# Frequency-gate block and Mamba-type sequence block: the sequence half rewritten with new engine orders and with the roots on ScalarE

### What does this kernel compute?

```python
u = _layernorm(z, ln1_w, ln1_b)
zxbcdt = u @ in_proj_w.T                      # gate z 256, x 256, B 64, C 64, dt 8 heads
xc = silu(causal depthwise conv of 4 taps over x, B, C, + conv_b)
dt = softplus(dt + dt_bias);  A = -exp(A_log)
h_t = h_{t-1} * exp(dt_t * A) + dt_t * x_t (x) B_t;   y_t = h_t . C_t
y = y + D * x;  yg = y * silu(z_gate)
yn = yg * rsqrt(mean(yg**2) + 1e-5) * ssm_norm_w
z = z + _wn_linear(yn @ out_proj_w.T, ff)
h = _layernorm(z, ln2_w, ln2_b)
return z + _wn_linear(gelu(_wn_linear(h, fc1)), fc2)
```

### What was edited?

The second half is rewritten; the first half stays. A step now holds pieces of up to seven quads (t to t-6), and every engine has a new order of pieces.

- TensorE: the products of the decays contract over 32 rows, each group of rows of the array serving one image row, instead of 128; dt is made transposed by four 32-column products, and one transpose turns it back; the sums of squares are products with 8 columns of ones instead of 128; the bias and scale of the second LayerNorm and its centring are folded into the weights of fc1.
- VectorE: the skip is one addition of a ready `xd` per pair of rows instead of two multiply-adds; the 128x1024 right operand `rz` goes to GpSimd; two 128x128 operations (`left`, `right_rows`) are added; the bias of dt and the variance leave.
- GpSimd: the power instructions, the left operand and one centring leave; `right` and the products `direct0`, `direct1` come in.
- ScalarE: adds the bias of dt and three roots, each an Ln and an Exp over 128x4; B and C share one Silu (C is then moved by DMA). Its three hand-written table loads are gone.

```diff
-    head, last = 6, 4
+HEAD, LAST, AHEAD = 8, 6, 0
...
-                for half in range(2):
-                    pe.matmul(four(ps[:, D_BANK[g] + half, :]), l4[:, g, :], rz[:, 4 * half:4 * half + 4, :],
-                              start=True, stop=False)
+                for half in range(2):
+                    for g, bank in ((2, 6), (3, 4)):
+                        rows = slice(32 * g, 32 * g + 32)
+                        pe.matmul(four(ps[:, bank + half, :]), l4[rows, :], rz[rows, 4 * half:4 * half + 4, :], start=True, stop=False)
...
-                pool.tensor_tensor(ry[:, :], rsv[:, :], mhalf[:, :], ALU.pow).then_inc(ry_p, 1)
...
+            def log_y(x):
+                act.wait_ge(sums_done, x.n + 1)
+                act.activation(ry[:, :], ps[:, 4, 0:32:8], ACT.Ln, bias=eps[:, 0:1]).then_inc(log_y_done, 1)
...
+            def root_y(x):
+                act.wait_ge(log_y_done, x.n + 1)
+                act.activation(ry[:, :], ry[:, :], ACT.Exp, scale=-0.5).then_inc(root_y_done, 1)
...
-                    act.preload_act_table(ACT.Silu)
...
-                    act.preload_act_table_set("natural_log_exp_and_others")
...
-                    act.preload_act_table(ACT.Gelu)
```

More of the change, by code:

```diff
@@ L809, in looped @@
         return lambda k: Step(m * 2 + (s - k), m + (s - k) // 2, (s - k) % 2)
-    for t in range(-1, head):
+    for t in range(-AHEAD, HEAD):
         body(fixed(t))
-    with engine.Fori(head // 2, steps // 2 - 1) as m:
+    with engine.Fori(HEAD // 2, steps // 2 - 1) as m:
         for s in range(2):
             body(looped(m, s))
-    for t in range(steps - 2, steps + last + 1):
+    for t in range(steps - 2, steps + LAST + 1):
         body(fixed(t))
@@ L924, in sequence_block @@
[L924 to L932, removed]
@@ new lines, in sequence_block @@
+        mix1_done, sums_done, product_out_done, ffn1_done, ffn2_done, affine_u_done, newest0_done, second0_done = (
+            sem(n) for n in ("mix1", "sums", "product_out", "ffn1", "ffn2", "affine_u", "newest0", "second0"))
+        newest1_done, second1_done, newest2_done, second2_done, silu_x0_done, silu_z0_done, squares0_done, silu_x1_done = (
+            sem(n) for n in ("newest1", "second1", "newest2", "second2", "silu_x0", "silu_z0", "squares0", "silu_x1"))
+        silu_z1_done, squares1_done, silu_bc_done, bias_dt_done, absolute_done, exp_dt_done, log_dt_done, exps0_done = (
+            sem(n) for n in ("silu_z1", "squares1", "silu_bc", "bias_dt", "absolute", "exp_dt", "log_dt", "exps0"))
@@ new lines, in sequence_block @@
+        exps1_done, exps2_done, exps3_done, copy_h_done, gelu_done, stats_in_done, moments_in_done, log_in_done = (
+            sem(n) for n in ("exps1", "exps2", "exps3", "copy_h", "gelu", "stats_in", "moments_in", "log_in"))
+        root_in_done, stats_mid_done, moments_mid_done, log_mid_done, root_mid_done, log_y_done, root_y_done, third0_done = (
+            sem(n) for n in ("root_in", "stats_mid", "moments_mid", "log_mid", "root_mid", "log_y", "root_y", "third0"))
+        oldest0_done, third1_done, oldest1_done, third2_done, oldest2_done, one_more_done, rounding_done, positive_done = (
+            sem(n) for n in ("oldest0", "third1", "oldest1", "third2", "oldest2", "one_more", "rounding", "positive"))
@@ L942, in sequence_block, with four_rows @@
+        right_done, direct0_done, add_squares0_done, direct1_done, add_squares1_done, add_ffb_done, add_fc2b_done = (
+            sem(n) for n in ("right", "direct0", "add_squares0", "direct1", "add_squares1", "add_ffb", "add_fc2b"))
         rows = z1.rearrange("b h w c -> (b h) w c")
+        def four_rows(sp, n):
+            return rows[ds(sp.snap(n * 4), 4)].rearrange("r w c -> w r c")
         block = ctx.enter_context(nc.Block())
@@ L947, in _, with copy_c, load_in, load_res @@
         def _(sp):
[L948 to L952, removed]
             def store(x):
-                at, done = sp.snap(x.n), sp.snap(x.n + 1)
-                sp.wait_ge(fin_d, done)
+                sp.wait_ge(finish_done, x.n + 1)
+                at = sp.snap(x.n)
                 sp.dma_start(out[ds(at, 1)].rearrange("o w n -> w (o n)"),
                              outb[:, x.s].rearrange("p g n -> p (g n)")).then_inc(out_done[x.s], 16)
-            def body(at):
[L961 to L967, removed]
+            def copy_c(x):
+                sp.wait_ge(silu_bc_done, x.n + 1)
+                sp.dma_start(cmat[:, x.s], bc[64:P, x.s]).then_inc(c_in[x.s], 16)
+            def load_in(x):
+                sp.dma_start(zin[:, x.s], four_rows(sp, x.n)).then_inc(zin_in[x.s], 16)
+            def load_res(x):
+                held(sp.wait_ge, add_ffb_done, x.n - 1, QUADS)
+                sp.dma_start(zres[:, x.s], four_rows(sp, x.n)).then_inc(zres_in[x.s], 16)
+            def body(at):
+                at0, at2, at6 = at(0), at(2), at(6)
+                if at6:
+                    store(at6)
+                if at2:
+                    copy_c(at2)
+                if at0:
+                    load_in(at0)
+                if at2:
+                    load_res(at2)
             pipeline(sp, QUADS, body)
@@ new lines, in add_squares1 @@
+            def add_squares1(x):
+                pool.tensor_tensor(sqs[:, 2:4, :], sq[:, 1, :, 0, :], sq[:, 1, :, 1, :],
+                                   ALU.add).then_inc(add_squares1_done, 1)
+            def body(at):
+                at0, at1, at2, at3, at4, at6 = at(0), at(1), at(2), at(3), at(4), at(6)
+                if at3:
+                    right(at3)
+                if at6:
+                    norm_h(at6)
+                    add_fc2b(at6)
+                if at2:
+                    add_second1(at2)
+                    add_second2(at2)
+                if at1:
+                    norm_u(at1)
+                if at3:
+                    direct1(at3)
+                if at2:
+                    add_second0(at2)
+                if at4:
+                    add_squares0(at4)
+                    add_ffb(at4)
+                if at3:
+                    direct0(at3)
+                if at0:
+                    center_u(at0)
+                if at4:
+                    add_squares1(at4)
@@ L1159, in mix, with turn_dt, mix1 @@
+            def turn_dt(x):
+                pe.wait_ge(bias_dt_done, x.n + 1)
+                pe.transpose(ps[:, 5, 0:P], vt[:, :], ident[:, :]).then_inc(turn_dt_done, 1)
+            def mix1(x):
+                pe.wait_ge(exps1_done, x.n + 1)
+                pe.wait_ge(weigh2_done, x.n + 1)
+                for g in (2, 3):
                     at = (g % 2) * DINNER
@@ L1167, in sums @@
-            def sums(x):
-                for pair in range(2):
-                    pe.wait_ge(sqs_p[pair], x.n + 1)
-                held(pe.wait_ge, conv_d[2], x.n * 2 + 4, 2 * QUADS)
-                for g in range(4):
-                    mm = pe.matmul(ps[:, SS, g * P:(g + 1) * P], sqs[:, g, :], ones[:, :], start=True, stop=True)
-                mm.then_inc(ss_mm, 1)
-            def project_out(x):
-                for pair in range(2):
-                    pe.wait_ge(gate_d[pair], x.n + 1)
+                mm.then_inc(mix1_done, 1)
@@ new lines, in product_out, with ffn1, mix0 @@
+                        mm = pe.matmul(ps[:, 2, g * P:(g + 1) * P], ygt[:, x.s, g, j, :], wc[:, j, :], start=(j == 0), stop=(j == 1))
+                mm.then_inc(product_out_done, 1)
+            def ffn1(x):
+                pe.wait_ge(copy_h_done, x.n + 1)
+                pe.matmul(ps[:, 4, :], wt1[:, :], ht[:, :], start=True, stop=True).then_inc(ffn1_done, 1)
+            def mix0(x):
+                pe.wait_ge(weigh1_done, x.n + 1)
+                for g in (0, 1):
+                    at = (g % 2) * DINNER
+                    for h in range(HEADS):
+                        j, low = h // 4, HEADDIM * (h % 4)
+                        mm = pe.matmul(ps[low:low + HEADDIM, 0, at + j * P:at + (j + 1) * P],
+                                       dtx[:, 0, at + HEADDIM * h:at + HEADDIM * (h + 1)],
+                                       mmat[:, g, h * P:(h + 1) * P], start=True, stop=True)
+                mm.then_inc(mix0_done, 1)
@@ new lines, in turn_x0, with cumulate @@
+            def turn_x0(x):
+                pe.wait_ge(silu_x0_done, x.n + 1)
+                held(pe.wait_ge, log_y_done, x.n - 1, QUADS)
+                for k in range(4):
+                    mm = pe.transpose(ps[:, 4, k * P:(k + 1) * P], xs[:, x.s, k % 2, 0 + k // 2, :], ident[:, :])
+                mm.then_inc(turn_x0_done, 1)
+            def cumulate(x):
+                pe.wait_ge(exponent_done, x.n + 1)
+                held(pe.wait_ge, gate0_done, x.n - 1, QUADS)
+                pe.matmul(ps[:, 0, 0:P], dta[:, x.s].rearrange("p g r n -> p (g r n)"), tri[:, :], start=True, stop=True).then_inc(cumulate_done, 1)
@@ new lines, in turn_u, with turn_x1 @@
+            def turn_u(x):
+                pe.wait_ge(norm_u_done, x.n + 1)
```

(291 more changed lines are left out.)

757 lines of the change are left out of this document (271 added, 486 removed).

### What did one profiled run look like?

One profiled execution on the slowest core, in us unless ns is written; L12 is line 12 of the kernel. 1 busy time (PEld: TensorE's weight loads), 2 busy tenths in 40 slices (PEclk: granted clock), 3 DMA queues, 4 the chain that ended last, 5 costly groups with the idle time before them and its releaser, 6 DMA issues. The chain is left out here.

```text
span 3972.4 us, 94689 instructions
## 1 busy us (share of the span) xinstructions
PE 3684.1 (93%) x32455; PEld 2735.4 (69%) x32455; DVE 3559.2 (90%) x8912; ACT 3155.2 (79%) x4936; POOL 2735.7 (69%) x2769
## 2 busy tenths in 40 slices
PE   6988988888898959999999999999999999999998
PEld 4788588768858846666666666666666666666665
DVE  6878778787877859999999999999999999999997
ACT  4445735654573549999999999999999999999997
POOL 4068118605820657888888888888888888888886
PEclk9999999999999979999999999999999999999999
DMA  2033013202300321111111111111111111111110
GB/s 99 13 118 118 12 50 134 75 12 102 128 17 25 101 72 38 40 40 40 40 45 40 42 40 40 40 41 43 42 40 40 40 40 45 40 42 40 40 40 27
DMA packets 202731, 206.18 MB, mean 52 GB/s; under 512 B 14384, under 2 KB 149296, under 8 KB 198448
## 3 DMA queue, kind: packets, MB, share of 16 engines
q1 hardware_dynamic: 202544, 203.70, 15.5%
HBM read 136.55 MB, written 67.11 MB: 51 GB/s over the span
## 5 line engine op out<-in xcount | busy, mean ns | idle before, releaser
L1461 DVE TENSOR_TENSOR g_mmat<-g_emat,g_ps 128x1024 f32<-128x1024 f32 x512 | 624.9, 1221 | 2.5 <-ACT g_emat L1302 2.5
L1302 ACT ACTIVATE g_emat<-g_ps 128x1024 f32<-128x1024 f32 x512 | 496.6, 1022 | 87.5 <-PE g_ps L1148 86.0
L1404 DVE SCALAR_TENSOR_TENSOR g_acc<-g_ps,g_conv_w,g_acc 128x504 f32<-128x504 f32 (+1 forms) x768 | 563.3, 733 | 1.4 <-ACT g_tap L1270 1.4
L990 POOL TENSOR_TENSOR g_acc<-g_acc,g_tap 128x508 f32<-128x508 f32 x384 | 488.7, 1273 | 16.7 <-DVE g_acc L1404 4.4
L1145 PE MATMUL g_ps<-g_rz,g_l 128*128 128x512 f32 x1024 | 393.4, 465 | 0.5 <-ACT g_emat L1302 0.5
L251 PE MATMUL f_ps<-f_s_hi,f_wf_hi 128*128 128x256 f32 x1152 | 362.6, 315 | 4.9 <-DVE f_s_lo L536 4.9
L468 ACT ACTIVATE f_s_hi<-f_ps 128x384 fp32r<-128x384 f32 x256 | 125.9, 492 | 278.2 <-PE f_ps L239 273.4
L715 POOL MEMSET f_s_hi<- 128x192 f32 x4 | 1.0, 258 | 477.8 <-PE f_ps L371 477.8
L252 PE MATMUL f_ps<-f_s_lo,f_wf_hi 128*128 128x256 f32 x1152 | 328.1, 285 | 0.0
L253 PE MATMUL f_ps<-f_s_hi,f_wf_lo 128*128 128x256 f32 x1152 | 327.8, 285 | 0.0
L1102 PE MATMUL g_ps<-g_ut,g_wz 128*128 128x512 f32 x512 | 271.0, 611 | 43.5 <-DVE g_ygt L1477 43.5
(11 more groups left out here) (196 smaller groups left out, 12342.1 us busy)
## 6 DMA issues: line engine op xcount, KB each, us to landing
f_xt<-in_x_cols SPq DMA_DIRECT2D x32, 1024.0 KB, 4.9
f_xres<-in_x SPq DMA_DIRECT2D x128, 256.0 KB, 2.9
z<-f_zout SPq DMA_DIRECT2D x128, 256.0 KB, 2.0
g_zin<-z SPq DMA_DIRECT2D x128, 256.0 KB, 2.8
g_zres<-z SPq DMA_DIRECT2D x128, 256.0 KB, 2.9
out<-g_outb SPq DMA_DIRECT2D x128, 256.0 KB, 2.0
f_wf_raw<-in_w_f SPq DMA_DIRECT2D x1, 576.0 KB, 7.0
g_wx<-in_in_proj_t SPq DMA_DIRECT2D x1, 192.0 KB, 2.5
```

The source lines that it names most:

```text
L990: pool.tensor_tensor(acc[:, j, :, 1:], acc[:, j, :, 1:], tap1[:, j, :, 0:P - 1], ALU.add).then_inc(add_p[j], 1)
L1302: act.activation(emat[:, g, :].rearrange("p (b n) -> p b n", b=2), ps[:, D_BANK[g]:D_BANK[g] + 2, :], ACT.Exp).then_inc(e_a[g], 1)
L1404: dve.scalar_tensor_tensor(out=acc[:, j, :, k:], in0=four(ps[:, bank, :])[:, :, 0:P - k], scalar=conv_w[:, j, 3 - k:4 - k], in1=acc[:, j, ...
L1461: dve.tensor_tensor(mmat[:, g, :].rearrange("p (h n) -> p h n", h=HEADS), emat[:, g, :].rearrange("p (h n) -> p h n", h=HEADS), ps[:, CB, ...
```

### What were the times without the change?

| what | value |
|---|---|
| time, median of 3 runs | 3969.29 us (3967.73 to 3969.79) |
| the profiled execution, span | 3972.4 us |
| TensorE matmul busy over the span | 3684.1 us (93%) |
| VectorE busy | 3559.2 us (90%) |
| ScalarE busy | 3155.2 us (79%) |
| GpSimd busy | 2735.7 us (69%) |
| sequence half | about 1490 us to the end |

### What happened to the run time?

New time over old: 1.296, so slower.

The changed kernel takes 5144.1 us (median of 4 runs, 5143.1 to 5145.17) against 3968.8 us: a ratio of 1.296, 95% interval 1.294 to 1.298, 1,175 us slower.

The account below looks back on a forecast made before the run. ScalarE was taken to bound the step: 15.4 + 11.5 + 0.4 = 27.3 us against 19.4. 128 steps by 7.9 us are 1,011 us, plus 50 for filling and draining; 3,969 + 1,011 + 50 gives about 5,030 us, range 4,880 to 5,180.

Parts of the forecast that it names:

- The step that carried the forecast: ScalarE in the steady sequence half: automatic placement gives nine table loads a step instead of three, 11.5 us instead of 3.85.
- ScalarE's other work: ScalarE's work per step besides table loads: 14.7 us before, about 15.4 after losing one Silu and gaining dt's bias and roots.
- lost overlaps: On ScalarE, each of the six new loads ends an overlap with its neighbour, some 0.4 us a step together.
- The waits: In the steady step, ScalarE sets the 27.3 us and the other engines wait for it; no wait of its own counted.
- Filling and draining: At the ends of the sequence half's pipeline: the deeper pipeline adds about 50 us.
- VectorE gets a shorter list: VectorE per step: loses the 128x1024 right operand and some small pieces, so it does not set the end; no size given.
- TensorE's list: TensorE per step: shorter, with half or less of the decay products, so it does not set the end.
- The way to the other side: ScalarE's loads: one set serves Ln and Exp, three loads, about 19.2 us a step, about 3,930 us; chance of faster 0.09.

### Why was the prediction right, and where its terms were off?

**The main cause: table loads.** The step that carried the forecast was that, with no load named by hand, the sets loaded for Exp and for Ln would not serve each other, and that the new order of pieces would take nine loads a step instead of three. The trace of the changed kernel has these nine, at the nine places that the forecast named, 1.283 us each and 11.55 us in a step. With one hand-named load of the set that holds both functions put back, the kernel took 4334.8 instead of 5144.1 us: 809 of the 1,175 us lost, 69%. With the same load taken out of the kernel before, that one rose by 132 us. One load cost 1.03 us a step there and 1.05 here. In ScalarE's step of the changed kernel the six further loads are 7.70 of the 9.14 us added; taking them away gave back 809/128 = 6.32, because VectorE, with 20.4 us of work a step, then set the time.

The evidence lay in the trace of before, where the Exp of the set-up took a load (at 1458.93 us) and the first Ln after it another (at 1482.16 us), with none between. The Trainium skill says under "Table sets: the hidden batching unit" (ScalarE: Activation LUTs) that Ln then Exp is one load with `natural_log_exp_and_others`; the run with that set named by hand agrees: three loads a step. On "ScalarE activation tables: per-element evaluation and per-set limits", section "Table sets in the compiler and the runtime", the Trainium skill says that the compiler's back end places the loads, in each block by "greedy longest run". Such a choice would have picked one set for neighbouring Ln and Exp pieces; the nine loads in the trace differ, so the measurement decides. Which program placed them here, no run shows. Under "What ACT_TABLE_LOAD costs" (ScalarE: Activation LUTs) the Trainium skill puts a switch at 1.28 us plus a drain, 2.66 us together. Here a load starts 0.02 us after the piece ahead has ended and the piece behind starts 0.01 us after the load, 1.31 us in all: the load agrees, the drain does not show.

**ScalarE's other work: 0.6 us too large.** It was put at 15.4 us a step plus 0.4 for lost overlaps; it measured 15.18 us in all.

**The waits: the term that was too small.** The prediction had ScalarE never waiting, "with the other engines waiting for it", and 27.3 us a step. It measured 28.41 us. The difference is a wait of 1.41 us for the transposes of h and 0.27 us of small gaps, less what was too much in the other work. The wait goes with TensorE's clock, as the timeline of the engines and the windows around it show:

```profile
3409.21 0.66 PE L1101 MATMUL g_ps<-g_ut,g_wdt 128*32 128x128 f32 x8 [2.60 <-ACT g_emat L1408]
...
3412.49 1.93 PE L1122 MATMUL g_ps<-g_mmat,g_dtx 128*32 128x128 f32 x32
...
3414.35 1.11 PE L1131 MATMUL g_ps<-g_ident,g_hn 128*128 128x128 f32 x4
...
3415.50 0.60 ACT L1325 ACTIVATE g_ht<-g_ps 128x512 f32<-128x512 f32 x1 [1.41 <-PE g_ps L1131]
```

```profile
3409.20:3412.10 2.90, 2.48 (x17) 2.00 (x17) 2.90 (x4) 2.87 (x6) 1.86 (x2) 0.50 0.00 0
3412.10:3415.30 3.20, 3.20 (x38) 2.48 (x39) 1.13 (x3) 1.99 (x5) 0.41 (x1) 0.50 0.00 0
...
3418.30:3429.00 10.70, 7.30 (x67) 4.58 (x66) 9.84 (x21) 10.58 (x17) 7.79 (x8) 1.00 0.16 47
```

TensorE's granted clock is 0.97 from 3405.0 to 3409.2 us. Within that time it stands 2.60 us waiting for the late exponentials, then works at a granted clock of 0.50 (1.2 GHz) until about 3415 us. The 32 products at L1122 take 1.93 us; their twins at L1150 take 1.08 us at full clock in the same step. The transposes take 1.11 us, where the same form takes 0.60 (L1174). That is 1.4 us, the length of the wait. With the copy of h moved 2.2 us later in ScalarE's order the kernel gained 135 us, so the wait did cost time. With three loads a step instead of nine the wait fell to 0.06 us. So the loads cost time twice: once on ScalarE, once through the wait. That the pause of 2.60 us brought the clock down is read from the trace and not tested; a pause of 2.34 us later in the same step (L1167) was not followed by a fall.

**Filling and draining: too large.** 50 us were allowed for the deeper pipeline; 5 us are left once 128 steps by 9.14 us are taken out. The step of the kernel before was taken as 19.4 us and is 19.27, which adds 17 us over 128 steps.

**How near it came was partly luck.** Over 128 steps the wait that was left out is 180 us. The other work put too high (0.62 us a step, 79 us) and the filling (45 us) hid much of that; without these two the forecast would have been 4,906 us.

**"VectorE gets a shorter list": wrong.** The step counted what leaves (the 128x1024 operand and small pieces) and priced nothing that comes in. Two pieces came in, and operands moved from PSUM to SBUF, and pieces of 0.2 to 0.28 us became 0.6 to 1.06. VectorE went from 18.8 to 20.4 us a step. Under nine loads that is hidden. With one hand-named load for Exp and Ln it is not: 4334.8 us. Moving two of the small tiles back to PSUM took 233 us off that, 127 by shorter steps and the rest as the steps of 25.2 us vanished. TensorE's list, also forecast shorter, hardly shrank: 18.6 us a step in that run, at a granted clock of 1.00, against 18.9 before. GpSimd's did, from 16.3 to 14.6 in the changed kernel.

**The way to the other side: wrong.** The forecast gave about 3,930 us if one set served both functions. With just that, the kernel took 4334.8 us, still 9% slower than before, since VectorE's list sets the step: most steps took 21.04 us, with VectorE busy for 20.5 of them and ScalarE waiting 2.6 us a step on average for VectorE's gating, and 26 took about 25.2 us with TensorE at half the clock for part of them. The reason given for the chance of 0.09 for faster would not have made it faster.

**Open.** With one hand-named load for Exp and Ln and the two tiles in PSUM the kernel is at 4102.2 us, 131 us above the kernel before. TensorE, VectorE and ScalarE are then busy 93%, 95% and 91% of a steady window. In that run `dta` and `qr` still take 0.68 and 1.08 us and the step is 20.05 us. Whether these two account for the rest was not tried.

### To carry to other kernels

When hand-named table loads are removed or ScalarE's functions are put in a new order, walk down the order and count where the set must change, taking from a trace which functions one load really serves; a function on four values per row, 0.30 us here, can cost a load of 1.28 us. When a tile moves from PSUM to SBUF, price its VectorE pieces again beside what GpSimd does at that time. And look at what follows a long pause of TensorE: here, after one of 2.60 us, it worked for some 6 us at half the clock, and a piece on the path waited for it.

### What did the hardware show unexpectedly?

VectorE pieces whose tensors all lie in SBUF ended with GpSimd's running piece. Timeline of the changed kernel, both engines:

```profile
3419.18 1.26 POOL L1008 TENSOR_TENSOR g_acc<-g_acc,g_tap 128x508 f32<-128x508 f32 x1 [6.66 <-DVE g_acc L1553]
...
3419.66 0.82 DVE L1565 SCALAR_TENSOR_TENSOR g_vr<-g_vu,g_ve 128x32 f32<-128x32 f32 x1
...
3420.39 1.26 POOL L1011 TENSOR_TENSOR g_acc<-g_acc,g_tap 128x508 f32<-128x508 f32 x1
```

```profile
3421.10 0.59 DVE L1581 TENSOR_TENSOR g_dt<-g_vx,g_vr 128x32 f32<-128x32 f32 x1
3421.61 1.04 POOL L1016 TENSOR_TENSOR g_u<-g_uc,g_r 128x512 f32<-128x512 f32 x1
3421.73 1.06 DVE L1585 TENSOR_TENSOR g_dta<-g_dt,g_amat 128x128 f32<-128x128 f32 x1
```

GpSimd's piece from 3419.18 ends at 3420.44 us and VectorE's `vr` at 3420.48; the next from 3420.39 ends at 3421.65 and `dt` at 3421.69; the third ends at 3422.65 and `dta` at 3422.79. In the run with `ve` and `vr` in PSUM the first two took 0.18 us each. Lying in SBUF alone does not make a piece long: in the first step of the changed kernel `dta`, with the same operands, started while GpSimd stood idle (1481.28 to 1481.74 us) and took 0.29 us. The Trainium skill says on "SBUF — State Buffer", section "Who interferes with whom", that a VectorE instruction with two SBUF inputs contends with a GpSimd instruction that reads SBUF, through a shared read interface; the trace agrees in the end times above. That the second piece blocks until the first is done, as it says there of the pair, also fits these end times.

The 25.2 us steps of the run with one hand-named load for Exp and Ln show how far a lower clock reaches: with one stretch of 7.5 us at 0.50 (1.2 GHz) a step took 4.2 us more than the usual 21.04, although TensorE was busy only 19.0 us of a usual step. What brought the clock down there was not found: ahead of it TensorE had two waits of 0.78 and 0.91 us, and ahead of the usual step beside it, at a granted clock of 1.00, two of 0.79 and 0.91 us.
